# One table of expert biases in SBUF instead of a broadcast per tile, and a product moved to GpSimd

## The chip, the cores and the metric

One NeuronCore of a Trainium2 chip runs the whole program. The metric is the device time in microseconds (us) of one execution. The engines are TensorE (PE in the profile, its weight loads PEld), VectorE (DVE), ScalarE (ACT), GpSimd (POOL) and SyncE (SP, which here only issues DMAs).

## The reference

The input x is 16 x 512 tokens of 128 features. Everything is float32.

```python
xn = layernorm(x)
s  = attn_ref(xn, ...)          # RMS norm, state recurrence over 512 steps, residual, gated FFN, residual
g  = silu(ffn_ref(xn, Wg, W1, b1, W2, b2))
out = x + s * g

def ffn_ref(inp, Wg, W1, b1, W2, b2):            # E = 8 experts, two for each token
    probs = softmax(inp @ Wg); top_vals, top_idx = top_k(probs, 2)
    scores, mask = ...                            # normalised weights, one-hot mask
    h = relu((inp * mask_e) @ W1_e + b1_e)        # H = 256
    y = h @ W2_e + b2_e
    return sum over e of y * scores_e
```

So for a token with the experts lo and hi and the weights S_lo and S_hi, the bias part of the result is `S_lo * b2[lo] + S_hi * b2[hi]`. The table b2 is 8 x 128 floats, 4 KB.

## The kernel before

The program is written engine by engine, with semaphores, and the order on each engine's queue is the order of its code. It has two stages.

The first stage works on the 64 tiles of 128 tokens in their own order: layer norm, recurrence, dense FFN, and routing. At its end GpSimd scatters every token's row (x, s, the normalised u, the weights, the token number; 389 floats) into a DRAM table `slots`, sorted by pair of experts (`scatter`, L361 to L371, one indirect DMA for each of the 64 tiles). Each pair of experts gets whole tiles of 128 slots, so there are 91 slot tiles (`SLOT_TILES`), each with one known pair. The pair of each tile lies in SBUF as integers (`experts`).

The second stage goes over the 91 slot tiles, and every engine has its own loop over t:

- SyncE (L252 to L265) waits for all scatters, then for each tile loads the rows (`row_of(t)`, 194.5 KB) and two biases (`bias_of(t, 0)` and `bias_of(t, 1)`: one row of b2 of 512 bytes, broadcast to 128 partitions, 64 KB each). Which row of b2 is a register, loaded from `experts` for four tiles at a time (L256). The buffers are a ring of 16 tiles (`RING`): from tile 16 on, the load waits until the store of tile t - 16 has landed (`stored`, L261).
- TensorE (L1126 to L1185) runs for each iteration t: `x_transpose(t + 2)`, `first_product(t + 1)` (six products with the W1 of both experts), `wide_transpose(t)`, `second_product(t - 1)` (W2). It reads the weights at addresses from registers, loaded for four tiles at a time (L1173). `x_transpose(t)` waits for a count of 48 on `slots_loaded`, three DMAs of 16.
- ScalarE (L590 to L624): `x_high`, `moe_silu`, `relu`, `h_T_copy`.
- VectorE (L913 to L952), in each iteration: `combine(t - 2)` (L925 and L928, the two biases with their weights onto the product in PSUM), `gated(t - 4)` (L933, s times silu), `x_low(t + 2)` (L915), `relu(t + 1)` (L920), `add_x(t - 4)` (L937).
- GpSimd (L416 to L423) stores the finished tiles with an indirect DMA (L418), which puts each row at its token's place.

`W1_row0` (L66) is a staging buffer of the first stage, which `W1_shift` (L749) reads for the last time.

Of the kernel before, what the change touches and what calls it, by code (L numbers as in the profile page):

```python
# [5 lines left out]
P = 128  # L6
D = 128
# [9 lines left out]
E = 8  # L17
H = 256
HC = H // P
PAIRS = E * (E - 1) // 2  # L20
SLOT_TILES = (B * T + PAIRS * (P - 1)) // P
# [16 lines left out]
ALU = mybir.AluOpType  # L38
# [8 lines left out]
def build(nc, x, log_lambda, B_w, C_w, D_skip, ssm_norm_w, ffn_norm_w, w1, w2, w3, Wg, W1, b1, W2, b2, out):  # L47
# [3 lines left out]
    with ExitStack() as ctx:  # L51
# [59 lines left out]
        experts = sb("experts", [1, 2 * P], I32)  # L111
# [14 lines left out]
        pair_code_i, pair_hi_i, pair_no_i = (gate[3][:, i * PAIRS:(i + 1) * PAIRS].bitcast(I32) for i in range(3))  # L126

        h, h_T = gate[0:2], gate[2:4]
        xT_hi = [z_hi[i][:, 0:P] for i in range(2)]
        xT_lo = [z_lo[i][:, 0:P] for i in range(2)]  # L130

        def row_of(t):
            return rows[:, t % RING, :]

        def bias_of(t, k):
            return rows[:, RING + t % RING, k * D:(k + 1) * D]

        def out_of(t):
            return rows[:, RING + t % RING, 2 * D:3 * D]
# [1 line left out]
        def part_of(t):  # L141
            return rows[:, 2 * RING + t % RING, 0:D]

        def moe_of(t):
            return rows[:, 2 * RING + t % RING, D:2 * D]

        def silu_of(t):
            return rows[:, 2 * RING + t % RING, 2 * D:3 * D]

        def gated_of(t):  # L150
            return part_of(t)
# [6 lines left out]
        wide, wide_T, moe, columns = hid[0:2], hid[2:4], [state, ffn], [turn, inp]  # L158

        x_loaded = [sem(f"x{g}_loaded") for g in range(B)]  # L160
        small_loaded, in_loaded, ffn_loaded = sem("small_loaded"), sem("in_loaded"), sem("ffn_loaded")
        W1_loaded, b1_loaded, W2_loaded = [sem(f"W1_loaded{k}") for k in range(2)], sem("b1_loaded"), sem("W2_loaded")
        pad_made, pad_written, scattered = sem("pad_made"), sem("pad_written"), sem("scattered")
        pool_step, ident_made, pool_consts, dve_consts = sem("pool_step"), sem("ident_made"), sem("pool_consts"), sem("dve_consts")
        masks_made, tables_made, tokens_made = sem("masks_made"), sem("tables_made"), sem("tokens_made")
# [14 lines left out]
        table_step, tile_table, tile_table_t, experts_done = sem("table_step"), sem("tile_table"), sem("tile_table_t"), sem("experts_done")  # L180
# [6 lines left out]
        stored = [sem(f"stored{i}") for i in range(RING)]  # L187
# [30 lines left out]
        @block.sync  # L218
        def _(sp):
            def load_x(g):  # L220
                sp.dma_start(rows[:, g * TT:(g + 1) * TT, X0:X0 + D],
                             x_v[g:g + 1].rearrange("o p j d -> p (o j) d")).then_inc(x_loaded[g], 16)

            def load_W1(k):
                of = slice(k * E // 2, (k + 1) * E // 2)
                sp.dma_start(W1_stage[:, of], W1[of].rearrange("e d h -> d e h")).then_inc(W1_loaded[k], 16)
                sp.dma_start(W1_row0[:, of], W1[of, 0:1, :].rearrange("e d h -> d e h")
                             .to_broadcast([P, E // 2, H])).then_inc(W1_loaded[k], 16)

            for g in range(4):  # L230
                load_x(g)
            full = FF // P * P
            for w, raw in ((w1, w1_raw), (w3, w3_raw)):
                sp.dma_start(raw[:, 0:FF // P, :], w[0:full, :].rearrange("(c p) d -> p c d", p=P)).then_inc(ffn_loaded, 16)
                sp.dma_start(raw[0:FF - full, FC - 1, :], w[full:FF, :]).then_inc(ffn_loaded, 16)
            sp.dma_start(w2_raw, w2).then_inc(ffn_loaded, 16)
            for g in range(4, 8):
                load_x(g)
            load_W1(0)
            load_W1(1)  # L240
            for g in range(8, B):
                load_x(g)
            sp.dma_start(W2_all[:].rearrange("p e (c d) -> p e c d", d=D),
                         W2.rearrange("e (c p) d -> p e c d", p=P)).then_inc(W2_loaded, 16)
            sp.wait_ge(pad_made, 2)
            for n in range(0, SLOT_TILES, 13):
                sp.dma_start(slots.ap()[n * P:(n + 13) * P, :].rearrange("(n p) c -> p n c", p=P),
                             pad_row[:].unsqueeze(1).to_broadcast([P, 13, ROW])).then_inc(pad_written, 16)
            sp.wait_ge(W1_shifted, 2)
            sp.dma_start(W1_stage[0:1], b1.rearrange("(o e) h -> o e h", o=1)).then_inc(b1_loaded, 16)  # L250

            sp.wait_ge(scattered, TILES * 16)  # L252
            sp.wait_ge(experts_done, 1)
            for n in range(0, SLOT_TILES, 4):
                m = min(4, SLOT_TILES - n)
                _, of = nc.values_load_multi_w_load_instructions(  # L256
                    experts[0:1, 2 * n:2 * (n + m)], engines=[mybir.EngineType.SP], min_val=0, max_val=E - 1,
                    skip_runtime_bounds_check_because="the table holds experts counted on the chip, 0 to 7")
                for t in range(n, n + m):
                    if t >= RING:  # L260
                        sp.wait_ge(stored[t % RING], 16 * (t // RING))  # L261
                    sp.dma_start(row_of(t), slots.ap()[t * P:(t + 1) * P, :]).then_inc(slots_loaded[t % RING], 16)  # L262
                    for k in range(2):
                        sp.dma_start(bias_of(t, k), b2[bass.ds(of[2 * (t - n) + k], 1), :]  # L264
                                     .to_broadcast([P, D])).then_inc(slots_loaded[t % RING], 16)  # L265

        @block.gpsimd
        def _(pool):
# [144 lines left out]
            scatter(B - 2)  # L413
            scatter(B - 1)

            def store(t):  # L416
                pool.wait_ge(out_done, t + 1)
                nc.gpsimd.indirect_dma_start(  # L418
                    out_rows, bass.IndirectOffsetOnAxis(ap=row_of(t)[:, TOKEN:TOKEN + 1].bitcast(U32), axis=0),
                    out_of(t), None, bounds_check=B * T - 1, oob_is_err=False).then_inc(stored[t % RING], 16)  # L420

            for t in range(SLOT_TILES):
                store(t)  # L423
            for i in range(RING):
                pool.wait_ge(stored[i], 16 * len(range(i, SLOT_TILES, RING)))

# [200 lines left out]
        def _(dve):  # L627
# [285 lines left out]
            def x_low(t):  # L913
                dve.wait_ge(x_hi_done, t + 1)
                nc.vector.tensor_tensor(xT_lo[t % 2], columns[t % 2][:, 0:P], xT_hi[t % 2].bitcast(F32),  # L915
                                        ALU.subtract).then_inc(x_lo_done, 1)
# [3 lines left out]
                nc.vector.tensor_scalar(h[t % 2][:, H:2 * H], wide[t % 2][:, H:2 * H], row_of(t)[:, C_HI:C_HI + 1], 0.0,  # L920
                                        ALU.mult, ALU.max).then_inc(relu_dve, 1)

            def combine(t):
                dve.wait_ge(moe_mm, t + 1)
                nc.vector.scalar_tensor_tensor(part_of(t), bias_of(t, 0), row_of(t)[:, S_LO:S_LO + 1], moe[t % 2][:, 0:D],  # L925
                                               ALU.mult, ALU.add).then_inc(part_done, 1)
                dve.wait_ge(part_done, t + 1)
                nc.vector.scalar_tensor_tensor(moe_of(t), bias_of(t, 1), row_of(t)[:, S_HI:S_HI + 1], part_of(t),  # L928
                                               ALU.mult, ALU.add).then_inc(moe_done, 1)

            def gated(t):
                dve.wait_ge(silu_done, t + 1)
                nc.vector.tensor_tensor(gated_of(t), row_of(t)[:, S0:S0 + D], silu_of(t), ALU.mult).then_inc(gated_done, 1)  # L933

            def add_x(t):
                dve.wait_ge(gated_done, t + 1)
                nc.vector.tensor_tensor(out_of(t), gated_of(t), row_of(t)[:, X0:X0 + D], ALU.add).then_inc(out_done, 1)  # L937

            x_low(0)
            x_low(1)  # L940
            relu(0)
            for t in range(SLOT_TILES + 4):
                if 2 <= t < SLOT_TILES + 2:
                    combine(t - 2)
                if t >= 4:
                    gated(t - 4)
                if t + 2 < SLOT_TILES:
                    x_low(t + 2)
                if t + 1 < SLOT_TILES:
                    relu(t + 1)  # L950
                if t >= 4:
                    add_x(t - 4)  # L952

        @block.tensor
        def _(pe):
# [168 lines left out]
            ffn_product(B - 1, range(TT))  # L1124

            def x_transpose(t):  # L1126
                pe.wait_ge(slots_loaded[t % RING], 48 * (t // RING + 1))
                if t >= 2:
                    pe.wait_ge(x_lo_done, t - 1)
                pe.transpose(columns[t % 2][:, 0:P], row_of(t)[:, U0:U0 + D], ident[:]).then_inc(x_t, 1)  # L1130
# [83 lines left out]
```

## Time and profile before

| what | value |
|---|---|
| median of 3 runs | 469.88 us (469.34 to 471.2) |
| profiled execution, device time | 474.57 us |
| its span on the core | 472.9 us |
| busy in the span | PE 384.6, PEld 354.8, DVE 305.0, POOL 257.4, ACT 235.2 us |
| DMA | 73.90 MB, mean 156 GB/s |

The page cuts the span into 40 slices of 11.8 us and gives each engine's busy share in tenths. PE's line, `0774997999999999960059999999999999986860`, has two breaks after the start: one near slice 18 (about 213 to 243 us, between the stages) and a thinner stretch near slices 35 to 38 (about 414 to 455 us, the end of the second stage). The share of DMA, `8899999500003333344355559997987988676500`, rises to 9 in the middle of the second stage.

### The profile page before, as it was taken

How to read it: one execution, taken by the hardware profiler on the slowest of the kernel's cores; microseconds unless marked ns; L12 is line 12 of the kernel's file. 1: busy time of each engine (PE TensorE's matmuls, PEld its weight loads, DVE VectorE, ACT ScalarE, POOL GpSimd, SP SyncE). 2: the span in 40 equal slices, each digit the busy share in tenths (PEclk: the TensorE clock that was granted, in tenths of full speed). 3: DMA queues.
4: the chain of work that ended last, by engine and by line, in shares of the span. 5: the costliest groups of instructions: out<-in, count | busy, mean ns of one | idle time of the engine just before them, and what ended most of it. 6: DMA issues, size and time to landing. Idle time of an engine off the chain costs nothing.

```text
span 472.9 us, 10212 instructions
## 1 busy us (share of the span) xinstructions
PE 384.6 (81%) x2802; PEld 354.8 (75%) x2802; DVE 305.0 (65%) x1058; ACT 235.2 (50%) x684; POOL 257.4 (54%) x302
## 2 busy tenths in 40 slices
PE   0774997999999999960059999999999999986860
PEld 0662886888878888850049999999999999985760
DVE  5858387675798865620017878877888888864470
ACT  1624755585724534300026666666666666653340
POOL 3968839859447788777401444444443544442251
PEclk9997899999999999995559999999999999999795
DMA  8899999500003333344355559997987988676500
GB/s 211 214 255 343 335 336 350 181 0 1 3 18 136 118 116 116 143 158 163 129 150 160 170 172 191 171 192 172 173 215 162 197 195 186 127 111 100 81 0 0
DMA packets 71596, 73.90 MB, mean 156 GB/s; under 512 B 8946, under 2 KB 66894, under 8 KB 71543
## 3 DMA queue, kind: packets, MB, share of 16 engines
q1 hardware_dynamic: 63048, 56.07, 49.9%
q0 software_dynamic: 7008, 16.96, 9.7%
q8 instruction: 26, 0.43, 0.4%
q10 hardware_dynamic: 1488, 0.22, 0.4%
q14 instruction: 26, 0.21, 0.2%
HBM read 38.15 MB, written 36.83 MB: 159 GB/s over the span
## 4 chain that ended last, share of the span: by engine, by line
PE 19%; POOL 18%; SPq 17%; DVE 15%; issue 13%; DMA 8%; ACT 8%; ACTq 0%; POOLq 0%
POOL slots L370 14%; SPq L264 9%; SPq L262 5%; DMA rows<-in_L_ffn_b_dram 4%; DVE gate L920 4%; ACT gate L600 4%; DVE rows L928 3%; DVE rows L925 3%; PE inp L981 3%; DMA out_dram<-rows 2%; DVE rows L937 2%; PE ffn L1044 2%; PE hid L957 2%; PE state L970 2%; PE hid L958 2%
## 5 line engine op out<-in xcount | busy, mean ns | idle before, releaser
L418 POOL DMA_INDIRECT out_dram<-rows x91 | 89.9, 988 | 141.0 <-DVE rows L937 134.9
L370 POOL DMA_INDIRECT slots<-rows,place_i x64 | 70.6, 1103 | 24.8 <-issue 24.8
L920 DVE TENSOR_SCALAR gate<-hid,rows 128x256 f32<-128x256 f32 x91 | 44.0, 484 | 38.7 <-ACT gate L600 38.7
L1140 PE MATMUL hid<-W_both,z_hi 128*128 x182 | 60.2, 331 | 0.5 <-issue 0.5
L1150 PE MATMUL hid<-ident,gate 128*128 128x128 f32 x364 | 55.4, 275 | 0.0
L607 ACT ACTIVATE gate<-hid 128x512 f32<-128x512 f32 x91 | 53.7, 590 | 0.5 <-PE hid L1150 0.4
L1141 PE MATMUL hid<-W_both,z_hi 128*128 x182 | 52.1, 286 | 0.0
L1142 PE MATMUL hid<-W_both,z_lo 128*128 x182 | 52.0, 286 | 0.0
L1160 PE MATMUL state<-W_all,gate 128*128 x368 | 49.3, 277 | 0.2 <-ACT gate L607 0.2
L1044 PE MATMUL ffn<-w2T,gate 128*128 128x128 f32 (+1 forms) x384 | 47.8, 275 | 0.8 <-DVE gate L741 0.8
L1160 PE MATMUL ffn<-W_all,gate 128*128 x360 | 48.4, 278 | 0.0
L1044 PEld LDWEIGHTS ffn<-w2T,gate 128*128 128x128 f32 (+1 forms) x384 | 46.2, 191 | 2.5 <-DVE gate L741 1.3
L499 ACT ACTIVATE gate<-hid 128x512 f32<-128x512 f32 (+1 forms) x48 | 28.1, 593 | 38.6 <-PE hid L959 38.5
L1160 PEld LDWEIGHTS state<-W_all,gate 128*128 128x128 f32 x368 | 45.4, 194 | 0.4 <-issue 0.4
L600 ACT ACTIVATE gate<-hid,rows 128x256 f32<-128x256 f32 x91 | 41.9, 461 | 7.2 <-PE hid L1142 6.9
L1160 PEld LDWEIGHTS ffn<-W_all,gate 128*128 128x128 f32 x360 | 44.6, 195 | 0.0
L611 ACT ACTIVATE rows<-rows 128x128 f32<-128x128 f32 x91 | 28.2, 310 | 32.7 <-DVE rows L928 32.3
L741 DVE TENSOR_TENSOR gate<-hid,gate 128x512 f32<-128x512 f32 (+1 forms) x48 | 31.9, 683 | 17.9 <-PE hid L959 10.0
L1150 PEld LDWEIGHTS hid<-ident,gate 128*128 128x128 f32 x364 | 42.4, 142 | 0.2 <-DVE gate L920 0.2
L1130 PE MATMUL turn<-ident,rows 128*128 128x128 f32 x46 | 13.2, 287 | 34.5 <-DMA rows<-in_L_ffn_b_dram 34.2
L594 ACT ACTIVATE z_hi<-turn 128x128 fp32r<-128x128 f32 x46 | 12.8, 278 | 55.8 <-PE turn L1130 55.8
L1140 PEld LDWEIGHTS hid<-W_both,z_hi 128*128 128x128 f32 x182 | 35.1, 193 | 1.6 <-issue 0.7
(188 smaller groups left out, 880.9 us busy)
## 6 DMA issues: line engine op xcount, KB each, us to landing
slots<-pad_row SPq DMA_DIRECT2D x7, 2528.5 KB, 24.8
rows<-slots SPq DMA_DIRECT2D x91, 194.5 KB, 6.3
rows<-in_L_ffn_b_dram SPq DMA_DIRECT2D x182, 64.0 KB, 6.3
rows<-in_L_attn_x_dram SPq DMA_DIRECT2D x16, 256.0 KB, 6.4
out_dram<-rows POOLq DMA_INDIRECT x91, 7.5
W_stage<-in_L_ffn_W_dram SPq DMA_DIRECT2D x2, 512.0 KB, 7.8
W_row<-in_L_ffn_W_dram SPq DMA_DIRECT2D x2, 512.0 KB, 11.3
slots<-rows,place_i POOLq DMA_INDIRECT x64, 2.8
```

Source lines behind the costliest of these rows:

```text
L264: sp.dma_start(bias_of(t, k), b2[bass.ds(of[2 * (t - n) + k], 1), :] .to_broadcast([P, D])).then_inc(slots_loaded[t % RING], 16)
L370: nc.gpsimd.indirect_dma_start(slots.ap(), bass.IndirectOffsetOnAxis(ap=place_i[:, t:t + 1], axis=0), rows[:, t, :], None).then_inc(scatte ...
L418: nc.gpsimd.indirect_dma_start(out_rows, bass.IndirectOffsetOnAxis(ap=row_of(t)[:, TOKEN:TOKEN + 1].bitcast(U32), axis=0), out_of(t), None ...
L600: nc.scalar.activation(h[t % 2][:, 0:H], wide[t % 2][:, 0:H], ACT.Relu, scale=row_of(t)[:, C_LO:C_LO + 1]).then_inc(relu_act, 1)
L607: nc.scalar.activation(h_T[t % 2][:], wide_T[t % 2][:], ACT.Copy).then_inc(h_T_done, 1)
L920: nc.vector.tensor_scalar(h[t % 2][:, H:2 * H], wide[t % 2][:, H:2 * H], row_of(t)[:, C_HI:C_HI + 1], 0.0, ALU.mult, ALU.max).then_inc(rel ...
L1044: made = pe.matmul(ffn[:, j * D:(j + 1) * D], gate[n % GATES][0:k, of], w2T[0:k, f, :], start=(f == 0), stop=(f == FC - 1))
L1140: pe.matmul(at, xT_hi[t % 2], W_hi, start=True, stop=False)
L1141: pe.matmul(at, xT_hi[t % 2], W_lo, start=False, stop=False)
L1142: made = pe.matmul(at, xT_lo[t % 2], W_hi, start=False, stop=True)
L1150: made = pe.transpose(wide_T[t % 2][:, c * P:(c + 1) * P], h[t % 2][:, c * P:(c + 1) * P], ident[:])
L1160: made = pe.matmul(moe[t % 2][:, 0:D], h_T[t % 2][:, (k * HC + c) * P:(k * HC + c + 1) * P], W, start=(k == 0 and c == 0), stop=(k == 1 an ...
```

## The change

- `b2_all`, the first 1024 floats of `W1_row0` in each partition, holds the whole of b2, broadcast to all partitions by one DMA on SyncE, issued after the b1 load, when `W1_row0` is free.
- SyncE's second-stage loop has no register loads and no bias loads: one DMA for each tile. TensorE's wait is for a count of 16 instead of 48.
- VectorE loads the expert numbers into registers itself, every fourth iteration, at the head of the iteration, and `combine` reads its two biases from `b2_all` at addresses from those registers. Before its loop VectorE waits for `experts_done` and `b2_loaded`.
- `gated` is issued on GpSimd instead of VectorE, in the order gated(t), store(t - 1).
- `add_x(t - 4)` moves from the end of VectorE's iteration to the place that `gated` had.

```diff
+        b2_all = W1_row0[:, 0:E * D // H].rearrange("p a (b d) -> p (a b) d", d=D)
...
             sp.dma_start(W1_stage[0:1], b1.rearrange("(o e) h -> o e h", o=1)).then_inc(b1_loaded, 16)
+            sp.dma_start(b2_all, b2.rearrange("(o e) d -> o e d", o=1).to_broadcast([P, E, D])).then_inc(b2_loaded, 16)
 
             sp.wait_ge(scattered, TILES * 16)
-            sp.wait_ge(experts_done, 1)
-            for n in range(0, SLOT_TILES, 4):
-                m = min(4, SLOT_TILES - n)
-                _, of = nc.values_load_multi_w_load_instructions(
-                    experts[0:1, 2 * n:2 * (n + m)], engines=[mybir.EngineType.SP], min_val=0, max_val=E - 1,
...
-                for t in range(n, n + m):
-                    if t >= RING:
-                        sp.wait_ge(stored[t % RING], 16 * (t // RING))
-                    sp.dma_start(row_of(t), slots.ap()[t * P:(t + 1) * P, :]).then_inc(slots_loaded[t % RING], 16)
-                    for k in range(2):
-                        sp.dma_start(bias_of(t, k), b2[bass.ds(of[2 * (t - n) + k], 1), :]
-                                     .to_broadcast([P, D])).then_inc(slots_loaded[t % RING], 16)
+            for t in range(SLOT_TILES):
+                if t >= RING:
+                    sp.wait_ge(stored[t % RING], 16 * (t // RING))
+                sp.dma_start(row_of(t), slots.ap()[t * P:(t + 1) * P, :]).then_inc(slots_loaded[t % RING], 16)
...
+            def gated(t):
+                pool.wait_ge(silu_done, t + 1)
+                nc.gpsimd.tensor_tensor(gated_of(t), row_of(t)[:, S0:S0 + D], silu_of(t), ALU.mult).then_inc(gated_done, 1)
...
             for t in range(SLOT_TILES):
-                store(t)
+                gated(t)
+                if t:
+                    store(t - 1)
+            store(SLOT_TILES - 1)
...
-            def combine(t):
+            def combine(t, of):
+                bias = [b2_all[:, bass.ds(of[k], 1), :].rearrange("p o d -> p (o d)") for k in range(2)]
                 dve.wait_ge(moe_mm, t + 1)
-                nc.vector.scalar_tensor_tensor(part_of(t), bias_of(t, 0), row_of(t)[:, S_LO:S_LO + 1], moe[t % 2][:, 0:D],
+                nc.vector.scalar_tensor_tensor(part_of(t), bias[0], row_of(t)[:, S_LO:S_LO + 1], moe[t % 2][:, 0:D],
                                                ALU.mult, ALU.add).then_inc(part_done, 1)
...
-            def gated(t):
-                dve.wait_ge(silu_done, t + 1)
-                nc.vector.tensor_tensor(gated_of(t), row_of(t)[:, S0:S0 + D], silu_of(t), ALU.mult).then_inc(gated_done, 1)
...
+            dve.wait_ge(experts_done, 1)
+            dve.wait_ge(b2_loaded, 16)
+            of = {}
             x_low(0)
             x_low(1)
             relu(0)
             for t in range(SLOT_TILES + 4):
+                if t % 4 == 0 and t < SLOT_TILES:
+                    m = min(4, SLOT_TILES - t)
+                    _, numbers = nc.values_load_multi_w_load_instructions(
+                        experts[0:1, 2 * t:2 * (t + m)], engines=[mybir.EngineType.DVE], min_val=0, max_val=E - 1,
...
                 if 2 <= t < SLOT_TILES + 2:
-                    combine(t - 2)
+                    combine(t - 2, of[t - 2])
                 if t >= 4:
-                    gated(t - 4)
+                    add_x(t - 4)
                 if t + 2 < SLOT_TILES:
                     x_low(t + 2)
                 if t + 1 < SLOT_TILES:
                     relu(t + 1)
-                if t >= 4:
-                    add_x(t - 4)
...
             def x_transpose(t):
-                pe.wait_ge(slots_loaded[t % RING], 48 * (t // RING + 1))
+                pe.wait_ge(slots_loaded[t % RING], 16 * (t // RING + 1))
```

## Rows read from the trace of the kernel before

**Rows 1.** Busy us by stretch: PE, PEld, DVE, ACT, POOL; PEclk, DMA share, GB/s.
```profile
300.00:400.00 100.00, 99.74 (x870) 98.96 (x870) 81.24 (x275) 66.53 (x184) 45.18 (x46) 1.00 0.88 185
...
418.00:452.00 34.00, 25.99 (x186) 24.15 (x185) 17.98 (x59) 14.59 (x40) 9.72 (x10) 0.90 0.58 88
```

**Rows 2.** Timeline of PE: start us, us, line, operation, shapes [idle before <-releaser].
```profile
239.50 0.45 PE L1130 MATMUL turn<-ident,rows 128*128 128x128 f32 x1 [30.57 <-DMA rows<-in_L_ffn_b_dram]
...
243.12 0.58 PE L1140 MATMUL hid<-W_both,z_hi 128*128 x1 [0.46 <-issue]
...
248.83 0.27 PE L1130 MATMUL turn<-ident,rows 128*128 128x128 f32 x1
...
350.91 0.27 PE L1130 MATMUL turn<-ident,rows 128*128 128x128 f32 x1
...
353.90 0.60 PE L1150 MATMUL hid<-ident,gate 128*128 128x128 f32 x4
...
355.23 0.27 PE L1130 MATMUL turn<-ident,rows 128*128 128x128 f32 x1
...
450.23 0.27 PE L1130 MATMUL turn<-ident,rows 128*128 128x128 f32 x1
```

**Rows 3.** Waits of SP's queue: who <- whom: us in total, times, longest.
```profile
SPq L256 <- DMA slots<-rows,place_i: 59.7, 1, 59.7
...
SPq L262 <- DMA out_dram<-rows: 20.1, 19, 2.4
```

**Rows 4.** Chain that ended last, in order of time: start us, us, what.
```profile
234.13 0.73 SPq L256
...
407.91 10.49 DMA out_dram<-rows
...
435.64 12.19 DMA rows<-in_L_ffn_b_dram
```

**Rows 5.** Timeline of SP, first tile and one of the last six.
```profile
234.89 0.36 SPq L262 DMA_DIRECT2D rows<-slots  x1
...
430.09 3.63 SPq L264 DMA_DIRECT2D rows<-in_L_ffn_b_dram  x2
```

**Rows 6.** The page's DMA issues: KB each, median us to landing.
```profile
rows<-slots SPq DMA_DIRECT2D x91, 194.5 KB, 6.3
...
out_dram<-rows POOLq DMA_INDIRECT x91, 7.5
```

**Rows 7.** Register work of PE, by line: ns min/median/max.
```profile
L1173 PEldq TENSOR_LOAD <-experts x23: 588/591/831, 242.2 to 445.2; - x23
...
L1140 PEldq FUSED_REGOPS  x182: 46/46/46, 243.0 to 451.9; - x182
```

**Rows 8.** Timeline of VectorE in one tile of the steady stretch.
```profile
351.50 0.35 DVE L928 SCALAR_TENSOR_TENSOR rows<-rows 128x128 f32<-128x128 f32 x1
...
352.59 0.48 DVE L920 TENSOR_SCALAR gate<-hid,rows 128x256 f32<-128x256 f32 x1 [0.34 <-ACT gate L600]
...
352.99 0.28 DVE L937 TENSOR_TENSOR rows<-rows 128x128 f32<-128x128 f32 x1
```

**Rows 9.** Groups of GpSimd by shape: count | busy us, mean ns | idle.
```profile
L325 POOL TENSOR_TENSOR rows<-rows 128x512 f32<-128x512 f32 x16 | 20.5, 1278 | 1.3
...
L338 POOL TENSOR_TENSOR rows<-rows,q 128x16 f32<-128x16 f32 x8 | 1.7, 233 | 0.3
```

**Rows 10.** Timeline of GpSimd: one scatter, one store, the last store.
```profile
147.51 2.39 POOL L370 DMA_INDIRECT slots<-rows,place_i  x1 [0.30 <-issue]
...
354.07 1.00 POOL L418 DMA_INDIRECT out_dram<-rows  x1 [1.16 <-DVE rows L937]
...
462.31 0.98 POOL L418 DMA_INDIRECT out_dram<-rows  x1 [0.30 <-issue]
```

**Rows 11.** Timeline of VectorE under that scatter, first and last of three.
```profile
147.85 0.68 DVE L730 TENSOR_TENSOR z<-rows,rz 128x512 f32<-128x512 f32 x1
...
149.10 0.62 DVE L793 TENSOR_TENSOR ranks<-one_hot,start_row 128x448 f32<-128x448 f32 x1
```

More of the change, by code:

```diff
@@ L133, in row_of @@
             return rows[:, t % RING, :]
-        def bias_of(t, k):
-            return rows[:, RING + t % RING, k * D:(k + 1) * D]
         def out_of(t):
@@ L162, in build @@
         W1_loaded, b1_loaded, W2_loaded = [sem(f"W1_loaded{k}") for k in range(2)], sem("b1_loaded"), sem("W2_loaded")
+        b2_loaded = sem("b2_loaded")
         pad_made, pad_written, scattered = sem("pad_made"), sem("pad_written"), sem("scattered")
@@ L250, in _ @@
             sp.dma_start(W1_stage[0:1], b1.rearrange("(o e) h -> o e h", o=1)).then_inc(b1_loaded, 16)
+            sp.dma_start(b2_all, b2.rearrange("(o e) d -> o e d", o=1).to_broadcast([P, E, D])).then_inc(b2_loaded, 16)
             sp.wait_ge(scattered, TILES * 16)
-            sp.wait_ge(experts_done, 1)
-            for n in range(0, SLOT_TILES, 4):
-                m = min(4, SLOT_TILES - n)
-                _, of = nc.values_load_multi_w_load_instructions(
-                    experts[0:1, 2 * n:2 * (n + m)], engines=[mybir.EngineType.SP], min_val=0, max_val=E - 1,
-                    skip_runtime_bounds_check_because="the table holds experts counted on the chip, 0 to 7")
-                for t in range(n, n + m):
-                    if t >= RING:
-                        sp.wait_ge(stored[t % RING], 16 * (t // RING))
-                    sp.dma_start(row_of(t), slots.ap()[t * P:(t + 1) * P, :]).then_inc(slots_loaded[t % RING], 16)
-                    for k in range(2):
-                        sp.dma_start(bias_of(t, k), b2[bass.ds(of[2 * (t - n) + k], 1), :]
-                                     .to_broadcast([P, D])).then_inc(slots_loaded[t % RING], 16)
+            for t in range(SLOT_TILES):
+                if t >= RING:
+                    sp.wait_ge(stored[t % RING], 16 * (t // RING))
+                sp.dma_start(row_of(t), slots.ap()[t * P:(t + 1) * P, :]).then_inc(slots_loaded[t % RING], 16)
         @block.gpsimd
@@ L921, in relu @@
                                         ALU.mult, ALU.max).then_inc(relu_dve, 1)
-            def combine(t):
+            def combine(t, of):
+                bias = [b2_all[:, bass.ds(of[k], 1), :].rearrange("p o d -> p (o d)") for k in range(2)]
                 dve.wait_ge(moe_mm, t + 1)
-                nc.vector.scalar_tensor_tensor(part_of(t), bias_of(t, 0), row_of(t)[:, S_LO:S_LO + 1], moe[t % 2][:, 0:D],
+                nc.vector.scalar_tensor_tensor(part_of(t), bias[0], row_of(t)[:, S_LO:S_LO + 1], moe[t % 2][:, 0:D],
                                                ALU.mult, ALU.add).then_inc(part_done, 1)
                 dve.wait_ge(part_done, t + 1)
-                nc.vector.scalar_tensor_tensor(moe_of(t), bias_of(t, 1), row_of(t)[:, S_HI:S_HI + 1], part_of(t),
+                nc.vector.scalar_tensor_tensor(moe_of(t), bias[1], row_of(t)[:, S_HI:S_HI + 1], part_of(t),
                                                ALU.mult, ALU.add).then_inc(moe_done, 1)
-            def gated(t):
-                dve.wait_ge(silu_done, t + 1)
-                nc.vector.tensor_tensor(gated_of(t), row_of(t)[:, S0:S0 + D], silu_of(t), ALU.mult).then_inc(gated_done, 1)
             def add_x(t):
@@ L942, in _ @@
             for t in range(SLOT_TILES + 4):
+                if t % 4 == 0 and t < SLOT_TILES:
+                    m = min(4, SLOT_TILES - t)
+                    _, numbers = nc.values_load_multi_w_load_instructions(
+                        experts[0:1, 2 * t:2 * (t + m)], engines=[mybir.EngineType.DVE], min_val=0, max_val=E - 1,
+                        skip_runtime_bounds_check_because="the table holds experts counted on the chip, 0 to 7")
+                    for i in range(m):
+                        of[t + i] = numbers[2 * i:2 * i + 2]
                 if 2 <= t < SLOT_TILES + 2:
-                    combine(t - 2)
+                    combine(t - 2, of[t - 2])
                 if t >= 4:
-                    gated(t - 4)
+                    add_x(t - 4)
                 if t + 2 < SLOT_TILES:
```

## Prediction

> **What bounds the kernel now.** I read the busy time by stretch first. From 300 to 400 us PE is busy for 99.74 of 100 us at full granted clock; from 418 to 452 us only for 25.99 of 34 [rows 1]. So the second stage has two parts: one where PE is the bound, and an end where PE waits.
>
> The timeline of PE gives the pace. Two transposes that are two tiles apart start at 350.91 and 355.23 us, which is 2.16 us a tile [rows 2]. The first product starts at 243.12; the transpose of tile 4 at 248.83; that of tile 90, the last, at 450.23. Between those transposes lie 86 tiles and 201.4 us. At 2.16 us a tile they would take 185.8. So **15.6 us are lost** in the steady part, and the second row of [rows 1] shows where most of it lies.
>
> The chain of waits says on what: a store that took 10.49 us to land (from 407.91), SP's issues after it, and a load, put down to the biases, that took 12.19 us (from 435.64) [rows 4]. SP waited 20.1 us, 19 times, for stores to land before it could load again [rows 3], and near the end the two bias issues of one tile alone kept it 3.63 us [rows 5]. The ring explains why landing times matter. One of 16 buffers is held from its load's issue, over six tiles of work (13.0 us) and 1.8 us of store (0.80 from `add_x`'s end at 353.27 to the start at 354.07, then 1.00) [rows 8, 10], to the store's landing. With the median landings, 6.3 and 7.5 us [rows 6], that is 28.6 us, 1.79 us a tile for 16 buffers, under PE's 2.16. With the 12.19 and 10.49 us of the end it is 37.5, or 2.34 a tile, over it.
>
> **Start of the stage.** Before: the register load takes 0.73 us from 234.13 [rows 4], SP issues the first row load at 234.89 [rows 5], PE's first transpose starts at 239.50, released by a bias, and the first product at 243.12 [rows 2]. After: no register load, so the row load goes about 0.7 us earlier; the second row is the second DMA instead of the fourth. The first row then lands, by half of the median landing [rows 6], near 237.5, the second half a microsecond later, and TensorE's own register load (0.59 us in the median, 0.83 for the first [rows 7]) comes before the first product, near 239. Nothing in the trace shows this load alone. If it is as slow as the median landing, 6.3 us, the second row is there at 241 and the product at 242, a gain of 1; with half, a gain of 4. I take 4, as the queue is empty at that moment, and keep 1 as the end.
>
> **The supply.** Per tile the stage moves 194.5 KB of rows, 128 KB of biases and 64 KB of output; the change takes the 128 away and two of three issues on SP. At the 185 GB/s of 300 to 400 us [rows 1] the 258.5 KB left take 1.40 us, and the ring's 28.6 us stay under 16 x 2.16 = 34.6 us. I take the whole 15.6 us as gone; the other end is none of it. What is late next is PE itself, at 2.16.
>
> **VectorE.** It loses a 128x128 product, the size of `add_x`: 0.28 us [rows 8]. It gains a register load every fourth tile; PE's takes 0.59 us [rows 7], so 0.15 a tile, and two address computations, 0.046 each on PE [rows 7], so 0.09. These nearly cancel. But a load is one block at the head of the iteration, in front of `combine`, `add_x`, `x_low` and `relu`, and ScalarE's silu and relu wait behind `combine`, PE behind `x_low` and `relu`. The cover: `relu` ends at 353.07 and PE takes its result at 353.90 [rows 2, 8], 0.83 us later; VectorE also idles 0.34 us before each `relu` [rows 8]. A block of 0.59 fits. Cost taken: 0. Without the cover: 23 x 0.59 = 13.6 us. Below zero it can't go, as PE is the bound there.
>
> **GpSimd.** It gains 91 products of 128x128. The nearest rows are 1.278 us for 512 columns and 0.233 for 16 [rows 9]; between them 128 columns take 0.47 us (0.32 if I scale the large one down, 1.28 if it cost as much as the large one). A store takes 0.98 to 1.00, and stores back to back lie 0.30 apart [rows 10]. One tile is then 0.47 + 0.30 + 1.00 = 1.77 us under a pace of 2.16: hidden, with 0.39 to spare. The wait of `gated` for silu holds back only store(t - 1) behind it, which has to wait for `add_x(t - 1)`, three iterations later in VectorE's loop, anyway; gated(t + 1) comes one store later and has about 1.7 us before `add_x(t + 1)` asks for it.
>
> Against this speaks a collision. A scatter that started at 147.51 took 2.39 us [rows 10] instead of about 1; under it VectorE ran three operations with both inputs in SBUF, from 147.85 to 149.72 [rows 11], and the scatter ended 0.18 us after them. In the new loop the second operation of `combine` (0.35) and `add_x` (0.28) [rows 8] are of that kind, 0.63 us a tile. They leave GpSimd 1.53 us, and its 1.47 us of work (the gap may lie under them) just fit. I take 0. If GpSimd loses of 0.63 the share that the scatter lost (1.4 of 1.87 us, so 0.47), it needs 2.24 a tile, 0.08 over PE, and over 88 tiles that costs 7 us.
>
> The Trainium skill has this as a rule (SBUF — State Buffer, "Who interferes with whom"): VectorE and GpSimd share one pair of ports as an exclusive lock, which a VectorE instruction with two SBUF inputs takes against a GpSimd instruction that reads SBUF, and the loser stands still. That scatter agrees in kind. By the rule a GpSimd that is caught by both operations in every tile needs the whole 0.63 more, the second rival below.
>
> **The end and the rest.** PE's end to the end of the span changes only by GpSimd's order: the last stores lie back to back (0.30 idle before the one at 462.31 [rows 10]), and four products between them cost up to 4 x 0.47 = 1.9 us, nothing if they fit into those gaps. I take 1.5, as 0.47 is more than a gap. The one load of b2 (512 KB) is issued before SP's wait for the scatters, which lasts 59.7 us [rows 3]: hidden.
>
> **Sum.** 4.0 + 15.6 - 1.5 = 18.1 us. From the profiled 474.57 us (span 472.9 and 1.7 around it) that gives 456.5. The median of the runs is 4.69 lower than the profiled execution. If those 4.69 are the same after, the time is 451.8; if they are part of the waits that go, 456.5. I take the middle, **454**. The forecast's own range is 447 to 459.
>
> **Rivals.**
> - *Late DMA is slow for another reason.* From 418 to 452 us the DMAs moved only 88 GB/s at a share of 0.58 [rows 1]; if rows and stores alone get no more, 258.5 KB take 2.94 us a tile, and the last eleven tiles give 8.6 us back: 463. For: the share is not full there. Against: SP issues so slowly there just because of the bias loads [rows 5].
> - *The port lock in full.* 1.77 + 0.63 = 2.40 us a tile on GpSimd, 0.24 over PE, 88 tiles: 21 us, 475. For: the scatter's 2.39 us. Against: GpSimd waits for VectorE in each tile and can settle into its free time. With half the loss it is 2.09 to 2.24 and 454 to 461.
> - *GpSimd does product and store strictly one after the other (slower).* The 0.80 us between `add_x`'s end and the store's start [rows 8, 10] may begin only when the product is done: 0.47 + 0.80 + 1.00 = 2.27, and with the collision 2.90. `add_x` then waits for GpSimd, with `x_low` and `relu` behind it, and PE goes at that pace. It is slower than before from 2.16 + 18.1 / 88 = 2.37 us a tile on; 2.90 gives 65 us, 519. Against: stores back to back follow after 0.30, so the 0.80 can lie under the work before.
> - *The register loads on VectorE show.* 13.6 us: 468, about no change.
>
> **How the numbers follow.** Forecast 0.58; slow late DMA 0.09; GpSimd the bound with 2.2 to 2.3 us a tile (in series without the collision it is 2.27), 458 to 466, 0.13; register loads in full 0.03; GpSimd over 2.37 us, by the lock or in series, 0.11; something else on the fast side, under 447, 0.06. A measurement of this kernel can tell about 0.5% (2.3 us) from no change. Faster 0.85 (forecast, late DMA, a GpSimd slightly over PE, the fast rest), same 0.04 (the register loads and the edge of the GpSimd case), slower 0.11. The range is 446 to 466.
>
> **What would show it.** Right: PE's first product near 239 us, transposes 2.16 us apart to the last tile, no wait of PE for rows after the first, SP waiting for nothing but stores, GpSimd's product near 0.47 us. Wrong: transposes further apart in the middle of the stage, VectorE idle before `add_x` with GpSimd as releaser, stores longer than 1.0 us, or PE still waiting for `slots` rows after 418 us.

## The result and the profile after

The changed kernel takes **456.96 us** (median of 4 runs, 455.52 to 459.11) against 469.89 before: a ratio of 0.9725, 95% interval 0.968 to 0.9769. The forecast was 454, its range 446 to 466. A second series (e13) gave 457.0 us and 0.9625 (0.9588 to 0.9661), as before took 475.0 there. The two intervals don't meet, so ratios are compared only within one series below.

The profiled execution has a span of 454.4 us, 18.5 less than the 472.9 of before. I read PE first. Busy time by stretch, columns as in [rows 1]:

```profile
300.00:400.00 100.00, 100.00 (x880) 99.68 (x879) 75.29 (x232) 65.18 (x187) 69.33 (x93) 1.00 0.42 118
400.00:418.00 18.00, 18.00 (x161) 18.00 (x161) 13.74 (x42) 12.02 (x35) 12.66 (x17) 1.00 0.41 116
418.00:440.00 22.00, 19.76 (x169) 19.05 (x167) 15.63 (x48) 12.41 (x35) 15.33 (x21) 1.00 0.03 5
```

PE is busy all the time up to its last tiles, and from 300 to 400 us the DMAs need 0.42 of their time instead of 0.88. The stretch in which PE stood still for a quarter of the time is gone. The timeline of PE, as in [rows 2]:

```profile
236.82 0.45 PE L1133 MATMUL turn<-ident,rows 128*128 128x128 f32 x1 [27.67 <-DMA rows<-slots]
...
238.22 0.57 PE L1143 MATMUL hid<-W_both,z_hi 128*128 x1 [0.46 <-DVE z_lo L913]
...
244.70 0.27 PE L1133 MATMUL turn<-ident,rows 128*128 128x128 f32 x1
...
430.54 0.27 PE L1133 MATMUL turn<-ident,rows 128*128 128x128 f32 x1
```

These are the first transpose, the first product, and the transposes of tiles 4 and 90. The first product comes 4.9 us earlier than in [rows 2], tile 4's transpose 4.1. From tile 4 to tile 90 it takes 185.8 us instead of 201.4. From the last transpose to the end of the span it takes 23.9 us instead of 22.7. So 4.1 + 15.6 - 1.2 = 18.5, the whole difference of the spans. That the two spans can be compared so is because the last scatter, which starts the second stage, began at nearly the same time in both (231.34 and 231.56); over all runs below it lies between 229.5 and 234.3. In the experiments the least that these 86 tiles took is 185.2 us; what a kernel needs beyond that is called its loss, 16.2 for before and 0.6 for after.

The page's DMA issues, as in [rows 6]: rows and stores now land in 2.6 and 2.4 us in the median, from 6.3 and 7.5.

```profile
rows<-slots SPq DMA_DIRECT2D x91, 194.5 KB, 2.6
...
out_dram<-rows POOLq DMA_INDIRECT x91, 2.4
```

In its loop SP waits for nothing but stores, because the ring is full; the other wait is the one for the scatters ahead of the loop (as in [rows 3]):

```profile
SPq L256 <- DMA out_dram<-rows: 143.1, 66, 12.6
...
SPq L256 <- DMA slots<-rows,place_i: 59.3, 1, 59.3
```

What the two engines that changed do in one tile is seen in VectorE's and GpSimd's timelines near the end of the stage, as in [rows 8, 10]:

```profile
418.58 0.28 DVE L932 TENSOR_TENSOR rows<-rows 128x128 f32<-128x128 f32 x1
...
426.94 0.35 DVE L927 SCALAR_TENSOR_TENSOR rows<-W_row,rows 128x128 f32<-128x128 f32 x1
...
427.21 0.59 DVE L932 TENSOR_TENSOR rows<-rows 128x128 f32<-128x128 f32 x1
...
434.09 0.29 DVE L932 TENSOR_TENSOR rows<-rows 128x128 f32<-128x128 f32 x1
...
439.18 0.28 DVE L932 TENSOR_TENSOR rows<-rows 128x128 f32<-128x128 f32 x1
```

```profile
418.56 0.61 POOL L409 TENSOR_TENSOR rows<-rows 128x128 f32<-128x128 f32 x1
...
427.17 0.46 POOL L409 TENSOR_TENSOR rows<-rows 128x128 f32<-128x128 f32 x1
...
433.20 1.00 POOL L413 DMA_INDIRECT out_dram<-rows  x1 [1.15 <-DVE rows L932]
434.24 0.47 POOL L409 TENSOR_TENSOR rows<-rows 128x128 f32<-128x128 f32 x1
435.17 1.00 POOL L413 DMA_INDIRECT out_dram<-rows  x1 [0.47 <-issue]
...
439.10 1.04 POOL L413 DMA_INDIRECT out_dram<-rows  x1 [0.45 <-issue]
440.17 0.46 POOL L409 TENSOR_TENSOR rows<-rows 128x128 f32<-128x128 f32 x1
440.80 1.04 POOL L413 DMA_INDIRECT out_dram<-rows  x1 [0.16 <-issue]
```

Most products take 0.46 to 0.47 us (0.50 in the mean). The store at 435.17 starts 0.79 us after the end of its `add_x` (434.38), so it waited for VectorE, and the product of 434.24 to 434.71 lies inside that wait. At 440.80 `add_x` had ended 1.34 us before; there the store follows its product after 0.17 us, and the starts of two stores lie 1.70 us apart (439.10 to 440.80). That is GpSimd's own pace, under PE's 2.15.

The collision is there, and either engine can lose. At 427.21 `add_x` meets a product that started 0.04 us earlier and takes 0.59 us instead of 0.28; so it goes in 17 of the 91 tiles, where it starts 0.03 to 0.05 us after the product. At 418.56 the product takes 0.61 us and `add_x` its 0.28; in 33 tiles, where `add_x` starts from 0.02 us after to 0.09 before the product, the product takes 0.51 to 0.62. Where `add_x` starts 0.13 us or more ahead of it, neither is longer. The stores stay at 0.97 to 1.09.

### The profile page after: what moved, and what is told of

Its sections match the earlier page's. It is cut to its first block, busy times and chain, and to the rows that moved or that the text cites. A ratio compares the mean times of both kernels' runs of the same rounds, so it can differ in the third digit from the quotient of the medians.

```text
span 454.4 us, 9847 instructions
## 1 busy us (share of the span) xinstructions
PE 377.7 (83%) x2802; PEld 351.8 (77%) x2802; DVE 292.0 (64%) x967; ACT 231.2 (51%) x684; POOL 304.5 (67%) x393
## 4 chain that ended last, share of the span: by engine, by line
PE 54%; POOL 19%; issue 10%; DVE 6%; ACT 5%; DMA 3%; SPq 1%; DVEq 0%; POOLq 0%; ACTq 0%
POOL slots L361 15%; PE hid L1153 8%; PE ffn L1163 7%; PE state L1163 7%; PE hid L1143 4%; PE hid L1145 4%; PE hid L1144 4%; PE inp L984 3%; PE ffn L1047 2%; PE state L973 2%; PE hid L960 2%; PE hid L961 1%; PE hid L962 1%; DMA gate<-in_L_attn_w_dram 1%; ACT rows L446 1%
## 5 line engine op out<-in xcount | busy, mean ns | idle before, releaser
L413 POOL DMA_INDIRECT out_dram<-rows x91 | 91.7, 1008 | 56.8 <-issue 31.3
L409 POOL TENSOR_TENSOR rows<-rows 128x128 f32<-128x128 f32 x91 | 45.6, 501 | 18.3 <-ACT rows L609 15.5
L1047 PE MATMUL ffn<-w2T,gate 128*128 128x128 f32 (+1 forms) x384 | 49.1, 279 | 0.8 <-DVE gate L739 0.8
L1047 PEld LDWEIGHTS ffn<-w2T,gate 128*128 128x128 f32 (+1 forms) x384 | 47.5, 195 | 2.5 <-DVE gate L739 1.3
L927 DVE SCALAR_TENSOR_TENSOR rows<-W_row,rows 128x128 f32<-128x128 f32 x91 | 33.8, 372 | 13.0
```

Of the source, the lines that this page charges most:

```text
L409: nc.gpsimd.tensor_tensor(gated_of(t), row_of(t)[:, S0:S0 + D], silu_of(t), ALU.mult).then_inc(gated_done, 1)
L413: nc.gpsimd.indirect_dma_start(out_rows, bass.IndirectOffsetOnAxis(ap=row_of(t)[:, TOKEN:TOKEN + 1].bitcast(U32), axis=0), out_of(t), None ...
L1047: made = pe.matmul(ffn[:, j * D:(j + 1) * D], gate[n % GATES][0:k, of], w2T[0:k, f, :], start=(f == 0), stop=(f == FC - 1))
```

## The experiments

All series are compared with the kernel before, run on the same chip in the same series. Losses and the stretch after the last transpose are from each run's profile. A row without a ratio is a single execution; for before and after as profiled first, the loss is that of the profiled one. In the cuts of code `...` stands for lines left out, and the comments are the document's.

| run | time, us | ratio (95%) | loss | last transpose to end |
|---|---|---|---|---|
| before, as profiled first | 474.57 | | 16.2 | 22.7 |
| after, as profiled first | 456.96 median | 0.9725 (0.968 to 0.9769) | 0.6 | 23.9 |
| e0_before_again | 469.83 | | 12.3 | 22.6 |
| e1_table_only | 460.47 | 0.9821 (0.9787 to 0.9855) | 5.8 | 23.6 |
| e2_product_only | 470.15 | 1.0019 (0.9988 to 1.0049) | 10.1 | 23.5 |
| e7_fixed_rows | 454.12 | 0.9703 (0.9649 to 0.9756) | 0.0 | 23.4 |
| e9_one_row | 622.83 | | 155.7 | 22.8 |
| e8_spread_rows | 457.63 | 0.9685 (0.9639 to 0.9731) | 0.0 | 22.6 |
| e6_two_products | 465.96 | | 6.8 | 25.6 |
| e10_loads_moved | 453.64 | 0.9595 (0.9554 to 0.9635) | 0.2 | 23.0 |
| e11_same_row_in_tile | 461.37 | | 0.0 | 22.6 |
| e12_padding_pair | 460.09 | 0.9707 (0.9664 to 0.9751) | 0.9 | 22.7 |
| e13_after_again | 457.0 | 0.9625 (0.9588 to 0.9661) | 1.7 | 23.6 |
| e14_loads_moved_again | 454.65 | 0.9587 (0.9545 to 0.963) | 0.2 | 23.0 |

### The two halves of the change

**e1_table_only.** The changed kernel with the product and `add_x` put back.

```diff
-                gated(t)                     # GpSimd, between the stores
...
+                if t >= 4:
+                    gated(t - 4)             # VectorE
                 if t + 2 < SLOT_TILES:
                     x_low(t + 2)
                 if t + 1 < SLOT_TILES:
                     relu(t + 1)
+                if t >= 4:
+                    add_x(t - 4)
```

> The bias table in SBUF alone; the gated product stays on VectorE and add_x stays at the end of its iteration. Theory (the gain is the supply of rows and the start, the moved product carries none of it): about 456, ratio to before 0.965 to 0.978, as the changed kernel; PE's transposes 2.16 us apart to the last tile, and the stretch from the last transpose to the end of the span near the 22.7 us of before instead of 23.9. Rival (VectorE needs the relief, or its register loads show once it carries the product as well): tiles of more than 2.2 us, 460 to 468, ratio 0.98 to 1.0.

Measured: 460.47 us, 0.9821, and a loss of 5.8 us. The theory said that the moved product carries none of the gain, and that falls; so does the end that it expected to be short, as the last stretch takes 23.6 us without any product on GpSimd. The timeline of PE shows tiles of uneven length:

```profile
349.91 0.27 PE L1132 MATMUL turn<-ident,rows 128*128 128x128 f32 x1
...
352.09 0.27 PE L1132 MATMUL inp<-ident,rows 128*128 128x128 f32 x1
...
354.56 0.27 PE L1132 MATMUL turn<-ident,rows 128*128 128x128 f32 x1
...
356.71 0.27 PE L1132 MATMUL inp<-ident,rows 128*128 128x128 f32 x1
```

VectorE's timeline has the cause, here its `relu`:

```profile
352.32 0.48 DVE L911 TENSOR_SCALAR gate<-hid,rows 128x256 f32<-128x256 f32 x1 [0.34 <-ACT gate L591]
...
354.50 0.48 DVE L911 TENSOR_SCALAR gate<-hid,rows 128x256 f32<-128x256 f32 x1 [0.34 <-ACT gate L591]
...
356.85 0.48 DVE L911 TENSOR_SCALAR gate<-hid,rows 128x256 f32<-128x256 f32 x1 [0.34 <-ACT gate L591]
```

and the chain that ended last runs through VectorE there, with its register load (L940) in one iteration of four:

```profile
354.99 0.12 DVEq L940
...
363.86 0.14 DVEq L940
```

From `relu` to `relu` it takes 2.18 us in three iterations of four, and 2.35 in the one with the load. Their mean, 2.22, is what a tile took (191.0 us for the 86). So with the product still on VectorE this engine sets the pace, and the load isn't covered. The 2.18 is above PE's 2.15 too; whether the two address computations of `combine` are the reason, no run shows.

**e2_product_only.** The kernel before with only the product on GpSimd and `add_x` at its new place.

```diff
+                gated(t)                     # GpSimd, between the stores
...
-                    gated(t - 4)             # VectorE
+                    add_x(t - 4)
...
-                if t >= 4:
-                    add_x(t - 4)
```

> The gated product on GpSimd and add_x at its new place; the biases stay two broadcast DMAs a tile. Theory: no gain, 468 to 473, ratio 0.995 to 1.008, with PE still waiting for loads at the end of the stage and about 1 us more after the last transpose. Rival (the earlier add_x frees the buffers sooner and so mends the supply): 462 or less, ratio under 0.985.

Measured: 470.15 us, 1.0019, as the theory had it. PE still waits for biases at the end of the stage. So the product alone gives nothing; beside the register loads its move is worth some 4 to 5 us (a loss of 5.8 in e1 against 0.6 and 1.7 for the changed kernel).

**e7_fixed_rows.** No register loads on VectorE.

```diff
-                bias = [b2_all[:, bass.ds(of[k], 1), :].rearrange("p o d -> p (o d)") for k in range(2)]
+                bias = [b2_all[:, of[k], :] for k in range(2)]
...
-                if t % 4 == 0 and t < SLOT_TILES:
-                    m = min(4, SLOT_TILES - t)
...
-                    combine(t - 2, of[t - 2])
+                    combine(t - 2, (0, 1))
```

> The changed kernel without register loads and register addresses on VectorE: every tile takes rows 0 and 1 of the table. Theory (0.83 us of cover hide the loads): 455 to 458, ratio to before 0.968 to 0.977, the same as the changed kernel, and at most 1 us less in PE's part of the span. Rival (the loads show): 445 to 450, as 13.6 us come off.

Measured: 454.12 us and a ratio of 0.9703, 6.35 us under e1 in the same series. The loss is 0.0 instead of 0.6 (1.7 in e13). So the loads of after are covered in the stage but for that, and nothing like 13.6 us comes off.

From the first product to tile 4's transpose e7 takes 5.6 us and after 6.5, but that isn't the first register load: e0 and e8, with no load on VectorE, take 6.5 and 6.7. What differs is when TensorE's granted clock rises from 0.50 (1.2 GHz) to 1.00 (2.4 GHz). PE stood still before the stage, for 27.67 us in after, and starts it at 0.50. The stretches of two microseconds in which it rises, of after, e7 and e0:

```profile
242.00:244.00 2.00, 2.00 (x14) 2.00 (x14) 0.67 (x2) 1.19 (x3) 0.00 (x0) 0.70 1.04 370
```

```profile
238.00:240.00 2.00, 2.00 (x14) 2.00 (x14) 0.73 (x3) 1.18 (x4) 0.00 (x0) 0.69 1.00 327
```

```profile
246.00:248.00 2.00, 2.00 (x17) 2.00 (x17) 0.78 (x2) 1.33 (x4) 0.00 (x0) 0.87 0.48 160
```

By these mean clocks, an estimate, it rises 5.0 us after the first product in after and e0, and 2.9 in e7. In before it is 3.2 (0.91 from 246 to 248 us), and there the stretch takes 5.7 us. Why it is early in one execution and late in another, no run shows.

**e0_before_again.**

> The kernel before, a second profiled execution. Theory A (the 4.7 us by which the profiled execution exceeded the median are waits that vary from one execution to the next): the loss against 2.16 us a tile between the transposes of tiles 4 and 90 is another number, between 8 and 18 us, and the time moves with it. Theory B (recording adds a fixed time): the loss is again 15 to 16 us and the span again near 473.

Measured: 469.83 us, span 468.1, a loss of 12.3. That is theory A: the loss varies between executions, and the first profiled execution of before had a long one.

### Why PE waited at the end

In each profile that has the path of before (before, e0, e2) most of the loss sits at one place: from tile 83 or 84 on the transposes lie 3.1 to 4.5 us apart, up to the last. PE waits there for biases, in before for example:

```profile
424.05 0.33 PE L1130 MATMUL inp<-ident,rows 128*128 128x128 f32 x1 [1.18 <-DMA rows<-in_L_ffn_b_dram]
...
427.98 0.33 PE L1130 MATMUL turn<-ident,rows 128*128 128x128 f32 x1 [1.38 <-DMA rows<-in_L_ffn_b_dram]
```

In e0 and e2 this is the whole loss; in before it is 13.2 of 16.2 us, and the other 3.0 lie at tiles 15 to 20 and 27 to 36. Why those are slow in that execution, no run shows.

Counted from the routing of these inputs, the 28 pairs fill 79 tiles, so the last 12 of 91 are padding. For these, no pair matches in `tile_table_of_pairs`, both picks are zero, and both biases are row 0 of b2, tile after tile. SP loads ahead of PE, so the first of them still come in time.

**e9_one_row** and **e8_spread_rows** change which row is read. As the row is then known when the program is built, SP's 23 register loads (0.53 us each in before) go too; e9, e8 and e11 are alike in that.

```diff
-                        sp.dma_start(bias_of(t, k), b2[bass.ds(of[2 * (t - n) + k], 1), :]
+                        sp.dma_start(bias_of(t, k), b2[0:1, :]                                     # e9
+                        sp.dma_start(bias_of(t, k), b2[(t + 4 * k) % E:(t + 4 * k) % E + 1, :]     # e8
```

> The kernel before, but both bias DMAs of every tile read row 0 of b2 (the output has wrong biases), as they do before in the 12 padding tiles at the end. Theory (reading one and the same row with both DMAs of every tile is what slows the loads): SP's issues take some 4 us a tile from the start of the stage, PE's transposes lie about 4 us apart once the first 16 buffers are used, and the time is 580 to 640 us. Rival (the end is slow for another reason: the ring, the stores, the padding rows): 466 to 474 as before, slow only from tile 82 on.

> The kernel before, but the two bias DMAs of tile t read the rows t mod 8 and t + 4 mod 8 of b2 (the output has wrong biases), so the padding tiles at the end read two rows, and other ones in each tile. Theory (the same row twice slows the loads): the slow end goes, PE's transposes stay within 2.3 us of each other to the last, 455 to 461, ratio 0.97 to 0.982. Rival (bytes and number of DMAs of the biases): 466 to 473, ratio 0.992 to 1.005.

Measured: 622.83 and 457.63 us, both as the theory of the single row had it. In e9 the slow pace holds through the stage, from its first tiles on (4.4 and 4.1 us between the first three transposes) and not only once the 16 buffers have been used, as had been expected. So it is the loads themselves and not the ring. Its PE timeline:

```profile
404.10 0.33 PE L1130 MATMUL inp<-ident,rows 128*128 128x128 f32 x1 [1.35 <-DMA rows<-in_L_ffn_b_dram]
...
408.27 0.33 PE L1130 MATMUL turn<-ident,rows 128*128 128x128 f32 x1 [1.67 <-DMA rows<-in_L_ffn_b_dram]
...
412.30 0.33 PE L1130 MATMUL inp<-ident,rows 128*128 128x128 f32 x1 [1.50 <-DMA rows<-in_L_ffn_b_dram]
```

and SP's timeline there, where a tile's two bias issues last 2.29 to 2.61 us:

```profile
403.83 2.38 SPq L264 DMA_DIRECT2D rows<-in_L_ffn_b_dram  x2
...
407.12 2.29 SPq L264 DMA_DIRECT2D rows<-in_L_ffn_b_dram  x2
...
410.77 2.61 SPq L264 DMA_DIRECT2D rows<-in_L_ffn_b_dram  x2
```

Busy time from 300 to 400 us, first of e9, then of e8:

```profile
300.00:400.00 100.00, 65.50 (x475) 59.41 (x475) 47.73 (x151) 37.77 (x100) 24.75 (x26) 0.97 0.78 97
```

```profile
300.00:400.00 100.00, 100.00 (x885) 100.00 (x884) 82.60 (x280) 66.81 (x187) 45.60 (x47) 1.00 0.66 180
```

The same DMAs of the same size move 97 GB/s in e9 and 180 in e8. The 97 is near the 88 of the slow end of before [rows 1].

**e11_same_row_in_tile** reads one row with both DMAs of a tile, and another row in the next tile: `b2[t % E:t % E + 1, :]` for both.

> The kernel before, but both bias DMAs of tile t read the same row, t mod 8, so the row changes from tile to tile (the output has wrong biases). Theory A (it is the two DMAs of one tile on one row that slow each other): about 4 us a tile, 580 to 640 us, as with row 0 always. Theory B (it takes the same row over several tiles): 457 to 475.

Measured: 461.37 us and no loss, theory B (its time is above e8's as its stage starts later, tile 4's transpose at 251.78 us against 248.05). So the same row twice in one tile doesn't slow the loads by itself.

**e12_padding_pair** leaves the whole path of before as it is and gives the padding tiles other experts.

```diff
-                nc.vector.tensor_reduce(pair_of[:], passed_ends, AX.X, ALU.add).then_inc(table_step, 1)
+                nc.vector.tensor_reduce(pair_of[:], passed_ends[:, 0:PAIRS - 1], AX.X, ALU.add).then_inc(table_step, 1)
```

> The kernel before with one reduction over 27 of the 28 pairs, so that the padding tiles at the end count as the last pair, experts 6 and 7, instead of 0 and 0; the output is unchanged, the biases still come as two DMAs a tile. Theory (the loss of before is the padding tiles' reads of one row): no slow end, transposes within 2.5 us of each other, 456 to 462, ratio 0.97 to 0.983. Rival (the real tiles' bias loads cost the most of it): 464 or more, ratio above 0.985.

Measured: 460.09 us, 0.9707, loss 0.9, where after took 457.0 (0.9625) in the same series. Its last transposes:

```profile
427.18 0.27 PE L1130 MATMUL inp<-ident,rows 128*128 128x128 f32 x1
...
429.33 0.27 PE L1130 MATMUL turn<-ident,rows 128*128 128x128 f32 x1
...
431.49 0.27 PE L1130 MATMUL inp<-ident,rows 128*128 128x128 f32 x1
...
433.64 0.27 PE L1130 MATMUL turn<-ident,rows 128*128 128x128 f32 x1
```

They are 2.15 us apart to the last, with 182 bias DMAs and the 23 register loads of SP in place; its loss of 0.9 lies at tiles 13 to 20. By the ratios, 2.9 of the 3.75% of that series come with this one edit. It also shows that one row read tile after tile is not slow by itself: the padding tiles here read rows 6 and 7 in each of 12 tiles, with one DMA each. Slow is only what e9 and the padding of before do, both DMAs on one row, tile after tile.

### How much room GpSimd has, and a faster version

**e6_two_products** issues the product twice, the first time into `moe_of(t)`, which nothing reads any more.

```diff
+                nc.gpsimd.tensor_tensor(moe_of(t), row_of(t)[:, S0:S0 + D], silu_of(t), ALU.mult)
                 nc.gpsimd.tensor_tensor(gated_of(t), row_of(t)[:, S0:S0 + D], silu_of(t), ALU.mult).then_inc(gated_done, 1)
```

> The changed kernel with the gated product done twice on GpSimd (the first result is not used). Theory (a GpSimd tile is 1.00 for the store, 0.47 for the product and 0.50 of gaps, 1.97 us under PE's 2.155; one more product makes it 2.45): PE's transposes 2.4 to 2.5 us apart, 478 to 486. Rival (GpSimd has more room, since gaps shrink): 457 to 462.

Measured: 465.96 us, between the two. The theory's 2.45 us a tile is wrong: it took the wait for `add_x` for a gap of GpSimd's own. GpSimd's timeline:

```profile
385.76 1.08 POOL L414 DMA_INDIRECT out_dram<-rows  x1 [0.17 <-issue]
386.86 0.48 POOL L409 TENSOR_TENSOR rows<-rows 128x128 f32<-128x128 f32 x1
387.28 0.46 POOL L410 TENSOR_TENSOR rows<-rows 128x128 f32<-128x128 f32 x1
387.91 1.07 POOL L414 DMA_INDIRECT out_dram<-rows  x1 [0.17 <-issue]
```

One tile is 2.15 us: with `add_x` done 1.96 us before, the gap ahead of the store is 0.17 us instead of 0.47, so two products fit. The loss of 6.8 us comes in tiles of about 2.38 us, most often every other one.

**e10_loads_moved**, **e13_after_again**, **e14_loads_moved_again.** e10 moves VectorE's register loads and takes the last five products back:

```diff
+            load_numbers(0)
             x_low(0)
...
+                    if t - 4 >= LATE:                  # LATE = SLOT_TILES - 5
+                        late_gated(t - 4)              # on VectorE
                     add_x(t - 4)
                 if t + 2 < SLOT_TILES:
                     x_low(t + 2)
+                if (t + 3) % 4 == 0 and t + 3 < SLOT_TILES:
+                    load_numbers(t + 3)
```

> The changed kernel with the first register load of VectorE ahead of its wait for the stage's first tile, the later ones between x_low and relu, and the gated products of the last five tiles on VectorE. Theory: 0.9 us less between the first transpose and that of tile 4, 0.5 less in the stage, 1 to 2.5 less after the last transpose, together 452.5 to 455.5, ratio 0.963 to 0.970. Rival (the later loads now delay relu, which PE waits for): tiles of more than 2.2 us, 458 to 464.

> The changed kernel, a second time, beside the others on one chip: ratio 0.967 to 0.977 again; loss between the transposes of tiles 4 and 90 under 1 us.

> The changed kernel with VectorE's register loads and the last five products moved, a second time, beside the changed kernel on one chip. Theory: 1.5 to 4 us less than the changed kernel in the same call. Rival (the earlier difference is the chip's): within 1 us of it.

Measured: 453.64 us in one series (0.9595); in the next 454.65 beside 457.0 for after. The medians are 2.4 us apart, as expected, but the intervals of the two ratios (0.9545 to 0.963 and 0.9588 to 0.9661) overlap, so the gain is likely and not shown beyond doubt. By the profiles it is a loss of 0.2 instead of 0.6 to 1.7 and 0.6 to 0.9 less after the last transpose, where 1 to 2.5 had been expected. The 0.9 us that the first load's move was to give ahead of tile 4 didn't come: from the first transpose to tile 4's it takes 7.8 and 7.3 us, beside 7.9 and 7.7 for the changed kernel.

## Why the prediction was right, point by point

- **The start.** 4.0 forecast, 4.9 measured at the first product (238.22, forecast near 239) and 4.1 at tile 4's transpose. Other executions bear the larger size out: from the start of the last scatter to the first product before, e0, e2 and e12 take 11.7 to 12.1 us, and the seven profiles with the table 6.6 to 7.0. The 0.8 lost again by tile 4 is the later rise of the granted clock in that execution (see e7), which the sum didn't have; so the 4.1 is near the 4.0 by chance.
- **The supply, as a size.** 15.6 forecast as gone, 15.6 gone between the first two profiles. But 15.6 was the loss of one long execution; e0, whose time is that of the median, lost 12.3. The prediction left open whether the 4.69 us between the profiled execution and the median were part of the waits and took the middle. They were, for the most part: 3.9 us of loss, the rest before it. The branch "part of the waits that go" said 456.5, and 456.96 was measured.
- **The supply, as a cause.** Here the argument was wrong where the sum was right, and that is luck. It put the waits down to landing times and the ring, to 128 KB more a tile and to three issues instead of one. e8, e11 and e12 keep all bytes, all DMAs and the ring of 16 and lose 0.0 to 0.9 us. The runs showed in its place that the padding tiles read one row of b2 over and over, with both DMAs of each tile. The prediction's 1.40 and 2.94 us a tile also took a KB as 1000 bytes; with 1024 they are 1.43 and 3.01, which changes nothing. The rival "late DMA is slow for another reason" had pointed at the right rows, a share of 0.58 at 88 GB/s [rows 1]; it priced the change wrongly, as the table takes away just those reads.
- **VectorE.** The forecast of 0 holds in the stage within 2 us (a loss of 0.6 in after and 1.7 in e13, against 0.0 in e7). The cover is there only because the product goes: in e1, where it stays, VectorE sets the pace and 5.8 us are lost; 13.6 had been named for no cover at all.
- **GpSimd.** Product 0.47 forecast, 0.46 to 0.47 typical; store and product 1.77 forecast, 1.70 measured where GpSimd waits for nothing, with a gap of 0.17 ahead of the store and not 0.30. In series with the 0.80 it would have been 2.27. That is ruled out: the product lies inside the 0.79 us between `add_x` and the store (435.17), and in e6 two products fit into 2.15.
- **The collision.** Forecast at 0, with GpSimd's store as the possible loser. The stores kept their time. It is the products that collide: VectorE lost 0.3 us in 17 tiles, GpSimd 0.05 to 0.15 in 33, both inside their slack. By the Trainium skill (SBUF — State Buffer, "Who interferes with whom") the shared ports are an exclusive lock, and the order of issue decides who blocks. The trace agrees for `add_x`: VectorE waits where the product started 0.03 to 0.05 us earlier, GpSimd where `add_x` started 0.04 to 0.09 us earlier. It doesn't bear out a full stop in every overlap: the product of 427.17 began under `combine`, which ran from 426.94 to 427.29, and still took 0.46 us.
- **The end.** 1.5 forecast, 1.2 measured. That the four products between the last stores make it is only in part shown: with the last five products back on VectorE and the loads moved (e10, e14) 0.6 to 0.9 us come off, but e1, with no product on GpSimd, has 0.9 of the 1.2 as well.

## What to carry to other kernels

Ask which data a slow stretch handles, not only which engine waits: a stall that always sits at the same tiles can come from the addresses read there, and a kernel that changes only the addresses tells it in one run. A load that a queue has to do itself is free only while its engine has slack, so a second change that makes the slack can be worth more in company than alone. The sum should be made for the median, and a profiled execution that is 1% longer than the median is a hint that its waits are long too.

## What the runs showed of the hardware that was not expected

- Broadcast loads of one 512-byte row of DRAM to 128 partitions, two a tile, tile after tile, brought the DMAs from 180 to 97 GB/s (e8 against e9). A row that changes with each tile did not (e11). One row read tile after tile by one of the two DMAs did not either: e12's padding reads rows 6 and 7 so, and the real tiles of before read their lower expert's row over up to 21 tiles in turn, which in e0 lie 2.15 us apart (tile 4's transpose at 248.00 us, tile 20's at 282.46). How many reads of one row in a stretch of time it takes, and where they queue, no run shows. Both slow cases read row 0; another row for both DMAs was not tried.
- An indirect store on GpSimd starts 0.79 to 0.80 us after the end of the VectorE operation it waits for, whether a product runs on GpSimd in that time or not (after, 435.17; [rows 8, 10]). Where that operation ended over 1 us before, the store starts 0.17 us after the product ahead of it (after, 440.80; e6).
- Two operations of 128x128 with two SBUF inputs each, one on VectorE and one on GpSimd, cost each other 0.05 to 0.3 us when they start within 0.1 us of each other, and which one pays turns on a few hundredths of a microsecond (after, `add_x` against the product).
